# A 34-row matmul in the gated layer is given 128 rows

**Profile.** How to read it: one execution, slowest core, us unless ns; L and a number is a source line. 1 busy time by engine, 2 the same in 40 slices (tenths; PEclk the granted TensorE clock), 3 DMA queues, 4 the chain that set the end, 5 groups by cost and what they waited for, 6 DMA issues and landing times. The chain is left out here.

```text
span 2036.8 us, 32936 instructions
## 1 busy us (share of the span) xinstructions
PE 1775.7 (87%) x13440; PEld 947.7 (47%) x13440; DVE 1016.5 (50%) x1783; ACT 844.2 (41%) x818; POOL 89.0 (4%) x33
## 2 busy tenths in 40 slices
PE   5378999699999999999999999999999857666666
PEld 4248999355444444444444444444444423333333
DVE  5779987946122212112122302221222578999998
ACT  5639985411111221112111311131111346888887
POOL 2000000000000000000000000000000000323231
PEclk9579999899999999999999999999999968999999
DMA  8421110001000000000000000000000016655555
GB/s 314 162 86 44 44 45 3 24 1 72 1 1 0 1 1 1 1 1 1 1 1 1 1 1 1 1 1 1 1 0 1 1 44 131 114 113 108 112 112 108
DMA packets 152428, 84.25 MB, mean 41 GB/s; under 512 B 138856, under 2 KB 146664, under 8 KB 148968
## 3 DMA queue, kind: packets, MB, share of 16 engines
q1 hardware_dynamic: 152304, 82.42, 15.8%
HBM read 36.91 MB, written 5.64 MB: 21 GB/s over the span
## 5 line engine op out<-in xcount | busy, mean ns | idle before, releaser
L988 PE MATMUL psum<-arena 128*128 128x512 fp8e4 x2816 | 615.2, 380 | 8.1 <-DVE arena L1508 7.5
L1394 PE MATMUL psum<-arena 128*128 128x512 f16 x2160 | 487.0, 380 | 0.0
L988 PEld LDWEIGHTS psum<-arena 128*128 128x128 f16 x2816 | 275.1, 98 | 339.5 <-issue 12.1
L1394 PEld LDWEIGHTS psum<-arena 128*128 128x128 f16 x2160 | 201.6, 98 | 253.7 <-issue 27.2
L1948 DVE CUSTOM_DVE_ANT_0 arena<-psum,arena 128x1024 f32<-128x1024 f32 x256 | 302.0, 1249 | 2.5 <-issue 1.2
L1508 DVE SCALAR_TENSOR_TENSOR arena<-psum,arena 128x512 f16<-128x512 f32 x80 | 55.3, 692 | 436.2 <-ACT arena L1595 436.2
L2034 ACT ACTIVATE arena<-arena 128x2048 fp8e4<-128x2048 f32 x128 | 249.1, 1993 | 45.5 <-DVE arena L1948 45.5
L1848 PE MATMUL psum<-arena 128*128 128x512 f16 x512 | 162.1, 402 | 99.9 <-DVE arena L1948 93.6
L1604 ACT ACTIVATE arena<-psum,arena,scales 128x512 f32<-128x512 f32 x120 | 93.3, 777 | 368.6 <-PE psum L1394 368.6
L689 PE MATMUL psum<-arena 128*128 128x132 f16 x2048 | 191.3, 222 | 12.9 <-DVE arena L802 7.3
L1595 ACT ACTIVATE arena<-psum 128x512 f16<-128x512 f32 x80 | 47.8, 597 | 365.0 <-PE psum L988 365.0
(11 more groups left out here) (202 smaller groups left out, 1352.9 us busy)
## 6 DMA issues: line engine op xcount, KB each, us to landing
arena<-in_adj_dram SPq DMA_DIRECT2D x16, 1024.0 KB, 5.7
arena<-s_rows_dram SPq DMA_DIRECT2D x8, 1024.0 KB, 4.9
arena<-arena SPq DMA_DIRECT2D x48, 128.0 KB, 2.3
parts_dram<-arena SPq DMA_DIRECT2D x1, 3392.0 KB, 11.5
arena<-parts_dram SPq DMA_DIRECT2D x1, 3392.0 KB, 10.9
arena<-in_L_WgT_dram SPq DMA_DIRECT2D x1, 2304.0 KB, 14.9
arena<-in_x_dram SPq DMA_DIRECT2D x1, 2048.0 KB, 10.4
arena<-arena SPq DMA_TRANSPOSE x128, 3.0
```

Source lines behind the costliest of these rows:

```text
L988: mm = nc.tensor.matmul(c.psum[:, bank, :], values[:, j, k * P:(k + 1) * P], moving[b // FT][:, j, chunk * CH:(chunk + 1) * CH], start=(j ...
L1394: mm = nc.tensor.matmul(bank, mp[b][:, k, g * P:(g + 1) * P], mov, start=False, stop=(last and n == total))
```

**Old kernel.**

- median of the runs: 2038.36 us
- profiled execution, its own time: 2038.75 us
- its span: 2036.8 us
- PE busy: 1775.7 us (87%), 13440 matmuls
- DVE busy: 1016.5 us (50%)
- ACT busy: 844.2 us (41%)
- gated layer's steps: about 564 to 1600 us of the span
- degree matmuls (line 1382): 120, first at 564.7 us, last at 1599.7 us

**Task.**

```python
Af = A.astype(prop_state.dtype); AfT = Af.T
state = prop_state
for _ in range(5):
    s_in  = state @ in_W.T  + in_b
    s_out = state @ out_W.T + out_b
    a_in, a_out = Af @ s_in, AfT @ s_out
    a = jnp.concatenate([a_in, a_out, state], axis=-1)
    r = jax.nn.sigmoid(a @ r_W.T + r_b)
    z = jax.nn.sigmoid(a @ z_W.T + z_b)
    joined = jnp.concatenate([a_in, a_out, r * state], axis=-1)
    h_hat = jnp.tanh(joined @ h_W.T + h_b)
    state = (1.0 - z) * state + z * h_hat
out = jnp.tanh(state @ o1_W.T + o1_b) @ o2_W.T + o2_b
```

**Modification.** Two views take all 128 rows, the array of degree rows is cleared on all partitions once, early in the attention layer, and ScalarE waits for that before it writes the rows. The number of matmuls and of their columns stays.

```diff
-    spilled, pattern_made = sem("spilled"), sem("pattern_made")
+    spilled, pattern_made, rows_zero = sem("spilled"), sem("pattern_made"), sem("rows_zero")
...
             nc.vector.memset(c.pattern[:, 1:34:32], 1.0).then_inc(pattern_made, 1)
+            nc.vector.memset(degrees.rows, 0.0).then_inc(rows_zero, 1)
...
+                act.wait_ge(rows_zero, 1)
                 degrees.keep(act, g)
...
-                    nc.tensor.matmul(bank, uv[0:34, g * P:(g + 1) * P], deg_rows[0:34, j * CH:(j + 1) * CH],
+                    nc.tensor.matmul(bank, uv[:, g * P:(g + 1) * P], deg_rows[:, j * CH:(j + 1) * CH],
                                      start=first, stop=False)
```

**Forecast.** The prediction took TensorE to set the time during the five steps (busy 208.5 of 210 us). The 25 us of gaps, less perhaps 1 at the ends of steps, gave 2038.4 - 24 = 2014.4 us, range 2010 to 2020 us.

**Outcome.** New time over old: 0.9867, so faster.

The changed kernel takes 2010.62 us (2009.7 to 2012.37), the kernel before 2038.59 us in the runs beside it: a ratio of 0.9867, with a 95% interval of 0.985 to 0.9884. The profiled execution of the changed kernel took 2010.51 us, its span is 2008.6 us. The prediction of 2014.4 us had the direction and the mechanism right.

What follows compares the result with a forecast made beforehand.

Steps and rivals of the forecast that it cites:

- The main cause: Degree matmul in the gate tiles: switching between 34-row and 128-row operands loses about 0.1 us before and 0.1 after it.
- The size of the term: Gaps around the 120 degree matmuls in the five steps: 120 x 0.21 = 25 us saved with 128 rows.
- Less perhaps 1 at the ends of steps: Ends of the five steps, where VectorE's chain decides: perhaps 1 us of the 25 us gain is lost.
- its bound: Added clear of 2048 elements, before a VectorE wait of 5.41 us: at most some 1.8 us, counted as 0 to 0.5.

**Why the prediction was right, and where it was short.**

**The main cause.** It was predicted that a 34-row matmul among 128-row ones costs two gaps, one before and one after it, because the next weights aren't loaded under the running matmul, and that 128 rows close both. That is what the chip did. With the clear kept and the matmul put back to 34 rows the kernel took 2037.35 us, the same as before; with 128 rows it took 2010.62. The distance from one degree matmul to the next fell from 4.31 to 4.10 us, and the weight load, which had begun together with its matmul, now begins 0.2 us ahead of it. The price is one for each change of height: two 34-row matmuls in a row ran 0.22 us apart, at the full pace, with a gap only on the outer sides (2062.32 us, about 120 x 0.22 us more than before).

**Which row counts cost was left open.** The prediction spoke of 34 rows against 128 only. What counts is on which side of 64 rows the operand stands. With 65 rows the kernel took 2011.92 us, with 64 rows 2037.46 us. The traces of before could not have told this, as they hold only 34 and 128. The Trainium skill, "TensorEngine Tiling (Array Packing)", section "Tiling Modes", lists array heights of 128, 64 and 32 rows, and says that changing the mode, and not merely the tile, drains the engine. The step between 64 and 65 rows agrees with that list; no run here has 32 rows or fewer. The trace gives the price here, 0.1 us for each change. Whether the array empties first or only the load is held back, the trace leaves open: the gap of 0.1 us is about as long as one weight load of 0.093 us, so an exposed load alone would explain it.

**The size of the term was right.** 120 x 0.21 = 25 us were predicted for the gaps, and the first and last degree matmul came closer by 24.9 us. It could be read ahead because the engine sets the pace of these steps (208.5 of 210 us busy) and because the interval between equal points of the rhythm was taken, not the duration: the duration of the degree matmul changed only from 387 to 379 ns.

**"Less perhaps 1 at the ends of steps" was wrong.** The waits of TensorE for VectorE are 6.0 us in the steps and 3.0 and 2.7 us in the layer's output, in both traces. Those chains begin when TensorE delivers, so they moved along with it, and no gain was lost in them.

**The clear took half of its bound, and cost nothing.** At most 1.8 us were estimated, and 0 to 0.5 us of them counted, for 2048 elements of 2 bytes; it took 0.91 us, since it ran as 1024 elements of 4 bytes. The Trainium skill, "VectorE: DVE Perf Modes", section "Zero memsets can be issued as uint32 (trn2)", says that zeros of 1 or 2 bytes can be written as 4-byte words, and the row with its 128x1024 uint32 agrees. VectorE's next long wait for TensorE shrank by 1.03 us, and the copy behind it came 12.44 us after the first small clear, where it was 12.43: nothing reached the end.

**The gain beyond the gaps mostly goes with the run.** The forecast was 2014.4 us and had no term for work outside the gaps; the kernel took 2010.62. The gain between the two spans is 28.2 us, of which 24.9 are the gaps; 1.4 us came before the steps and 1.9 us after them, on unchanged work.

- The 1.4 us do not come from the change. The first degree matmul began at 564.7 us before and at 563.3 us after; but with 64 rows, where the gaps are open, it began at 563.3 us too, and with 65 rows, where they are closed, at 564.7 us.
- The larger piece of the 1.9 us is one group of 24 matmuls, which took 4.46 us at a mean granted clock of 0.63 before and 3.09 us at 1.00 after, each time after a wait of 2.72 us. With 65 rows, gaps closed, it took 4.15 us at 0.64; with two 34-row matmuls in a row, gaps open, 3.09 us at 1.00. So this clock does not follow the gaps.
- The rest is a group of 96 matmuls in the layer behind, 23.15 us at a mean clock of 0.90 before and 22.39 us at 0.93 after. Whether the change has a part in that is not shown.

Runs of one kernel differ as much: the 19 runs of the kernel before that were made beside the experiments reach from 2036.0 to 2039.42 us. Against their median of 2037.35 us the 65-row kernel, which ran beside them, gains 25.4 us, near to the 25 of the gaps.

**What to carry to other kernels.**

In a row of back-to-back matmuls look for the one with another number of contraction rows, and compare the interval over it with the interval between its neighbours. If it has 34 to 64 rows (fewer were not measured) among neighbours of 128 and TensorE sets the pace, zero rows that bring it over 64 cost no time in the stream and save, as measured here, 0.2 us each time it stands alone; where several small ones are needed, put them in a row, so that the change is paid once. The padding must be real zeros in the operands on both sides or in one with finite numbers in the other, and the clear belongs in a place where its engine waits anyhow.

**What was not expected of the hardware.**

- The step is sharp: 64 rows 4.31 us a tile, 65 rows 4.10, 128 rows 4.10. From 34 to 64 rows nothing is gained (34 rows 4.31 too), and from 65 to 128 nothing that the tile's interval shows.
- The matmul's own duration says nothing of the loss: 387 ns with 34 rows, 386 with 64, 381 with 65, 379 with 128. What gives it away is the idle time of the weight loader ("issue", 40.7 us in 96 places, more than the loss of 25 us), while the row of the matmul engine reads as busy throughout.
- The same group of 24 matmuls after the same wait of 2.72 us was granted a mean clock of 0.63, 0.64 or 1.00 in different profiles. A difference of a microsecond behind such a wait may belong to the run and not to the change.
